# Attention step: the value product ahead of the router's logits, masked keys and values ahead of the normalisation chain

## What was changed

On TensorE the value product of pair k-1 (ps_w from vb and pwT) now stands ahead of the logits' matmuls of pair k-3 instead of behind them. On ScalarE the copy of the value product (aoT) goes ahead of the copy of the logits likewise. On VectorE the masked keys and values of the next pair (kvd) are built right behind the score subtraction, ahead of the residual sum h1 and its layer norm statistics and of the exponentials' sums, instead of behind these. No operation is added or left out.

```diff
--- before.py
+++ after.py
@@ -1081,12 +1081,6 @@
                             ins = t_.transpose(ps_h[u][:, D + c * P:D + (c + 1) * P],
                                        pr.rows[:, group(k - 3, u), c * P:(c + 1) * P], pr.ident)
                         ins.then_inc(pe_did["nT"], 1)
-                    for u in places:
-                        after(pe, act_did["nT"], k - 3, u)
-                        for c in range(DC):
-                            ins = t_.matmul(ps_h[u][:, D:D + E], nT[u][:, c, :], pr.wroute[:, c, :],
-                                            start=(c == 0), stop=(c == DC - 1))
-                        ins.then_inc(pe_did["logit"], 1)
                 if has(k - 1):
                     for u in places:
                         after(pe, act_did["wT"], k - 1, u)
@@ -1095,6 +1089,13 @@
                             ins = t_.matmul(ps_w[u][0:KV1, t * P:(t + 1) * P], vb[(k - 1) % 2][u][:, t, :],
                                             pwT[u][:, t].rearrange("p j s -> p (j s)"), start=True, stop=True)
                         ins.then_inc(pe_did["av"], 1)
+                if has(k - 3):
+                    for u in places:
+                        after(pe, act_did["nT"], k - 3, u)
+                        for c in range(DC):
+                            ins = t_.matmul(ps_h[u][:, D:D + E], nT[u][:, c, :], pr.wroute[:, c, :],
+                                            start=(c == 0), stop=(c == DC - 1))
+                        ins.then_inc(pe_did["logit"], 1)
                 for m in chosen_at(k - 1):
                     first, n = BATCHES[m]
                     out = rank[:, 0:2 * n * E].rearrange("p (b e) -> p b e", e=E)
@@ -1162,10 +1163,6 @@
                         ins.then_inc(act_did["nT"], 1)
                 if has(k + 1):
                     heads(k + 1, 1)
-                if has(k - 3):
-                    for u in places:
-                        after(act, pe_did["logit"], k - 3, u)
-                        a.copy(pr.logits[:, group(k - 3, u), :], ps_h[u][:, D:D + E]).then_inc(act_did["logit"], 1)
                 if has(k - 1):
                     for u in places:
                         after(act, pe_did["av"], k - 1, u)
@@ -1173,6 +1170,10 @@
                         for jp in range(2):
                             ins = a.copy(aoT[u][jp * KV1:(jp + 1) * KV1], pairs[:, jp])
                         ins.then_inc(act_did["ao"], 1)
+                if has(k - 3):
+                    for u in places:
+                        after(act, pe_did["logit"], k - 3, u)
+                        a.copy(pr.logits[:, group(k - 3, u), :], ps_h[u][:, D:D + E]).then_inc(act_did["logit"], 1)
                 if has(k - 2):
                     for u in places:
                         after(act, dve_did["shift"], k - 2, U2 - 1)
@@ -1311,6 +1312,10 @@
                                         nmax[:, u, :].unsqueeze(2).broadcast_to([P, TG * NKV, S]),
                                         ALU.subtract).then_inc(dve_did["sub"], 1)
                         next(route, None)
+                if has(k + 1):
+                    for u in places:
+                        heads(k + 1, u)
+                        next(route, None)
                 if norm:
                     for u in places:
                         after(dve, pool_did["res"], k - 3, u)
@@ -1336,10 +1341,6 @@
                         next(route, None)
                         after(dve, dve_did["sum"], k, u)
                         v.reciprocal(den[:, u, :], den[:, u, :]).then_inc(dve_did["rden"], 1)
-                        next(route, None)
-                if has(k + 1):
-                    for u in places:
-                        heads(k + 1, u)
                         next(route, None)
                 if norm:
                     after(dve, pool_did["rstd"], k - 2, U2 - 1)
```

## The program it belongs to

```python
qkv = jnp.einsum('sbh,oh->sbo', ln1, qkv_weight)          # 16 heads, 4 key/value heads, 16 wide
scores = jnp.einsum('bgqsd,bgtd->bgqst', qb, kb) * scale
scores = jnp.where(causal, scores, jnp.finfo(scores.dtype).min)
attn = jax.nn.softmax(scores, axis=-1)
ao = jnp.einsum('bgqst,bgtd->bgqsd', attn, vb)
...
h1 = hidden_states + jnp.einsum('sbh,oh->sbo', ao, proj_weight)
x = _layer_norm(h1, ln2_weight, ln2_bias).reshape(-1, H)
logits = x @ router_weight
...
top_p, top_i = jax.lax.top_k(jax.nn.softmax(logits, axis=-1), 2)
```

## The kernel as it stood

| | |
|---|---|
| median of 3 runs | 1348.78 us (1328.69 to 1353.56) |
| the profiled execution | 1348.76 us, span 1347.0 us |
| mean granted TensorE clock | 0.934 |
| busy share of the span: PE / DVE / ACT / POOL | 89% / 69% / 62% / 47% |
| score matmuls of `positions` (L1041) | first at 426.8 us, last at 795.4 us |

### Profiler output for the unedited kernel

The page is one execution under the profiler, slowest core; times in us unless marked ns, Lnnn a source line. Parts: engine busy times, 40 slices in busy tenths (PEclk is TensorE's granted clock), DMA queues, the critical chain, the costliest instruction groups (busy, mean ns, idle before and its releaser), DMA issues. The chain is left out here.

```text
span 1347.0 us, 25065 instructions
## 1 busy us (share of the span) xinstructions
PE 1204.3 (89%) x8253; PEld 1070.8 (79%) x8253; DVE 924.2 (69%) x2148; ACT 838.8 (62%) x1850; POOL 628.9 (47%) x578
## 2 busy tenths in 40 slices
PE   4599999999996998889888883789999999999995
PEld 2389999999995777777777762579999999899995
DVE  2556656565655779887789884687777777777773
ACT  1057766666665677676667662657776677666771
POOL 0011212121212345787778777545655556555556
PEclk9799999999998799898889886899999999999998
DMA  9633323233321122333334334567667777677760
GB/s 309 166 115 92 124 82 116 82 116 93 105 71 43 48 71 75 97 120 111 109 99 131 105 112 151 182 156 176 172 158 171 184 179 181 162 167 174 169 159 8
DMA packets 122108, 173.14 MB, mean 129 GB/s; under 512 B 16704, under 2 KB 93536, under 8 KB 121440
## 3 DMA queue, kind: packets, MB, share of 16 engines
q1 hardware_dynamic: 93376, 137.31, 33.0%
q0 software_dynamic: 28608, 34.26, 14.0%
HBM read 105.64 MB, written 69.52 MB: 130 GB/s over the span
## 5 line engine op out<-in xcount | busy, mean ns | idle before, releaser
L1459 POOL DMA_INDIRECT out_rows<-y,row x156 | 264.3, 1695 | 214.7 <-DVE y L1688 100.2
L1619 DVE TENSOR_TENSOR hl<-h,hh 128x512 fp32r<-128x512 f32 x156 | 108.0, 693 | 105.5 <-ACT h L1563 104.9
L162 PE MATMUL py<-w2h,hh 128*128 128x256 f32 x624 | 175.7, 282 | 1.7 <-DVE y L1688 1.1
L164 PE MATMUL py<-w2h,hl 128*128 128x256 f32 x624 | 175.4, 281 | 0.0
L163 PE MATMUL py<-w2l,hh 128*128 128x256 f32 x624 | 175.3, 281 | 0.0
L1021 POOL DMA_INDIRECT slot_rows<-kept,slot x112 | 114.8, 1025 | 32.7 <-issue 30.7
L162 PE MATMUL ph<-xh,w1h 128*128 128x512 f32 x312 | 127.7, 409 | 0.0
L1562 ACT ACTIVATE hh<-ph 128x512 fp32r<-128x512 f32 x156 | 97.7, 626 | 47.8 <-issue 43.5
L163 PE MATMUL ph<-xl,w1h 128*128 128x512 f32 x312 | 124.5, 399 | 0.0
L164 PE MATMUL ph<-xh,w1l 128*128 128x512 f32 x312 | 124.1, 398 | 0.0
L162 PEld LDWEIGHTS py<-w2h,hh 128*128 128x128 f32 x624 | 117.6, 188 | 3.6 <-issue 1.9
(11 more groups left out here) (289 smaller groups left out, 3622.8 us busy)
## 6 DMA issues: line engine op xcount, KB each, us to landing
xr<-slot_rows SPq DMA_DIRECT2D x39, 532.0 KB, 6.3
w1e<-in_moe_w SPq DMA_DIRECT2D x39, 512.0 KB, 3.4
w2e<-in_moe_w SPq DMA_DIRECT2D x39, 512.0 KB
x_rows<-x SPq DMA_DIRECT2D x64, 256.0 KB, 2.2
xg<-x_rows SPq DMA_DIRECT2D x64, 256.0 KB, 3.3
xT<-in_xT SPq DMA_DIRECT2D x32, 256.0 KB, 2.7
x<-in_x SPq DMA_DIRECT2D x32, 256.0 KB, 3.5
out_rows<-res SPq DMA_DIRECT2D x64, 128.0 KB, 2.2
```

The source lines that it names most:

```text
L162: nc.tensor.matmul(out, at_a(ah), at_b(bh), start=first, stop=False, skip_group_check=True)
L164: return nc.tensor.matmul(out, at_a(al), at_b(bh), start=False, stop=last, skip_group_check=True)
L1459: g.indirect_dma_start(out=out, out_offset=bass.IndirectOffsetOnAxis(ap=row[m % NR][:, t:t + 1], axis=0), in_=y[m % 2][:, t, :], in_offset ...
L1619: v.tensor_tensor(hl[m % 2][:, f, 0:n], h[:, f, 0:n], hh[m % 2][:, f, 0:n].bitcast(F32), ALU.subtract).then_inc(hl_did, 1)
```

## Timing with the edit

Faster: a run takes 2.8% less time than it did.

| | before | after |
|---|---|---|
| median | 1340.78 us (4 runs, 1328.69 to 1353.56) | 1301.87 us (4 runs, 1301.26 to 1304.57) |
| profiled execution | 1348.76 us, span 1347.0 us | 1301.76 us, span 1299.9 us |
| granted TensorE clock, whole span | 0.934 | 0.954 |
| score matmuls, first to last start | 426.8 to 795.4 us | 427.6 to 746.8 us |

The ratio is 0.9718, with a 95% interval of 0.9669 to 0.9766: faster by 2.8%. The forecast of 1331 us, 1308 to 1350, was too slow. The gain lies in the attention step: from the first score to the last the kernel took 368.6 us before and takes 319.2 us now, 49.4 us less, or 11.9 against 10.3 us for a step; the span as a whole fell by 47.1 us.

A forecast was written before the change was run, and what follows sets the result against it. TensorE was taken to bound about 11 slow attention steps (13 us gain), VectorE 21 fast ones (8 us); less 3 us for kvd's early place, 18 us in all gave 1331 us, 8 times in 10 between 1308 and 1350.

The forecast's parts named there:

- TensorE's idle time ahead of the logits: Attention step: value product fills TensorE's 1.2 us wait for nT; 13 us in 11 slow steps, 8 us in 21 fast.
- would rather cost, 3 us: VectorE's step: kvd built early stands ahead of h1 and the exponentials' sum, so 3 us come off the gain.
- only 0.4 us a step: Fast steps, clock 0.97: VectorE bounds and has 0.7 us in 20 to give, 0.4 us a step, 8 us.
- The clock was put at nothing in the sum: TensorE's clock: more gain possible if the fuller TensorE keeps it, less if it falls more often; no size given.
- The way to the other side: Attention loop: kvd's 1.36 us half unfilled, 0.7 us in each of 32 steps, 1371 us; slower by over 2%: 0.07.

## Afterwards

### Why the prediction was wrong

The cause of the result has two parts. The larger is that the masked keys and values (kvd) no longer run beside GpSimd's two large two-input operations, and it acts mostly through TensorE's clock; the smaller is the value product ahead of the logits, which makes the steps shorter. Together they took the kernel from 1340.8 to 1301.9 us. At the old place the two engines held each other up: a kvd product had a median of 1208 ns, at the new one 683 ns, and the tiny shift behind it fell from a median of 997 ns to 319. With the value product early in both, moving kvd took the kernel from 1335.9 to 1301.9 us, 34.0 us; with GpSimd's two operations cut to a sixteenth or less of their elements the same move was worth 2.5 us (1294.0 to 1291.5). Moved alone, in the order of the kernel before, kvd gave about 24 us (ratio 0.9820), the value product alone about 9 (ratio 0.9935).

The Trainium skill, SBUF — State Buffer, section "Who interferes with whom", says that a VectorE instruction with two SBUF inputs contends with a GpSimd instruction that reads SBUF, and that which of them was issued first decides who waits. The traces agree: kvd has two SBUF inputs and rose from 676 to as much as 1552 ns beside GpSimd's multiplication, and the multiplication itself rose from 1037 to as much as 1568 ns.

1. *TensorE's idle time ahead of the logits would be closed by the value product, worth 21 us: right in kind.* The wait of 1.2 us a step is gone. Alone, though, the early value product gave only 8.8 us of 1348.9, because its kernel ran at a lower granted clock, 0.925 to 0.931 over the span. The executions of the kernel before, 1328 to 1350 us, follow their granted clock with 12.8 us for 0.01; held against that line, the value product is worth about 19 us at equal clock, an estimate from these runs.

2. *kvd had to move only so that the scores should not wait for it, and would rather cost, 3 us: this step failed.* Moving kvd alone gave 24 us (ratio 0.9820 of 1348.9). Nearly all of it came with the clock, 0.948 to 0.954 over the span; by the same line 1 us is left at equal clock, and the regular steps stayed at 10.4 us. I priced kvd at 0.68 us from one row of the timeline, and that was nearly its shortest case: over the attention part the 64 of them had a mean of 1136 ns. The second product of the same pair, 1.6 us further down in the timeline, took 1.55 us.

3. *In the fast stretches VectorE was busy 19.30 of 20 us, so only 0.4 us a step could be had: this step failed with it.* I took a busy share for an amount of work, and from the fullest of five fast stretches; the other four showed 17.27 to 18.47 us. Part of those 19.30 us was VectorE held up inside its instructions. The regular steps at full clock went from 10.4 to 10.6 us down to 9.4 us, about 1.1 us each instead of 0.4, and the median of all steps at full clock fell by 0.7 us. That VectorE did not bind them shows in the halves: with the value product early and kvd still at 1207 ns the steps at full clock took 9.0 to 9.5 us, and with kvd at 684 ns but the value product late they stayed at 10.4.

4. *The clock was put at nothing in the sum: this step failed, and it is the largest miss.* The text named it only as something that might give more or take some. The profiled executions had 0.934 over the span before and 0.954 after, and at 12.8 us for 0.01 that is about 26 of the 47 us between their spans, an estimate from these runs. The granted clock was at its lower level, 0.5, which is 1.2 GHz, or on its way there (below 0.75) in 81 us of the steps before and in 19 after. That this time has a price of its own was shown by seven unread matmuls added in the gap, in the order of the kernel before: more work, none brought forward, and 1328.1 us, ratio 0.9903. With kvd late and the value product early, similar matmuls gave 19.1 us, while kvd stayed at 1208 ns. The trace of that kernel without them shows the order of events: VectorE, drawn out by GpSimd, was busy 1.97 and 1.86 us in two stretches of 2 us, TensorE only 0.74 and 0.70 us in the same ones; then the granted clock fell from 1.00 to 0.50.

The Trainium skill, TensorE: Matmul & The Clock Gate, section "What's actually happening", puts the clock down to how busy TensorE has been recently, with two levels, 1.2 and 2.4 GHz. The filled gaps agree: the low-clock time fell from 81 to 53 us in the one pair of kernels, from 102 to 24 us in the other.

5. *The way to the other side, kvd's 1.36 us ahead of h1 and of the sums going into the loop: it happened in part and did not decide.* TensorE now waits 12.9 us in 190 us for h1, a wait that had been 2.0 us in the whole attention part before. With GpSimd's operations cut, the regular steps at full clock took 8.9 to 9.1 us with kvd late and 9.4 us with kvd early, so the early place does cost some 0.4 us in such a step; the clock that it saves is worth more.

The two halves do not undo one another: the product of their ratios is 0.9756, and both together measured 0.9718. How the 34 us of kvd's place divide between longer VectorE work and the clock is known from two sides: filling the gaps gave back 19 of them at a cost of its own, and the difference in granted clock, 0.927 against 0.953, is worth about 33 by the line above. The first is a lower bound that was measured, the second an estimate. What stays open is why the clock falls where it does.

### What to carry to other kernels

Before an engine is called full, compare the shortest and the median duration of its operations of one shape; where the median is far above, look in the timeline for what runs on the other engine at that time, VectorE beside GpSimd first. Two-input operations of these two engines are best put at places of the step where the other one issues DMAs or waits, even where the dependences would rather have them elsewhere: here the new place cost some 0.4 us in a regular step, and the clock paid more than that back. And count the time at TensorE's lower clock on both sides: closing a gap of TensorE is worth more than the gap where its clock falls behind such gaps. Where executions of one kernel differ, set their times against their granted clocks before comparing two kernels.

### What the runs showed of the hardware that was not expected

- Operations of hardly any size were held as long as large ones: the shift, 128x2, took up to 1.00 us (shortest 0.14) and a routing operation of 128x64 took 1.06 us (shortest 0.23) beside GpSimd's 128x512 multiplication, which takes 1.04 us on its own. The small operation took about as long as the large one lasts. It goes the other way too: GpSimd's multiplication cut to 128x16 had a median of 228 ns with kvd elsewhere and of 674 ns beside kvd, whose products take 0.68 us.
- Unread matmuls made a kernel faster: seven of 128x256 in each step, 27.8 us of TensorE's busy time in the records of the attention part, and 1% off the whole.
- A shorter step can cost clock. With the value product early and kvd late the undisturbed steps fell from 10.4 us to as little as 9.0 us, and the low-clock time rose from 81 to 102 us; about half of what the shorter steps gave was gone again (8.8 us measured, about 19 at equal clock by the estimate above).
- The clock did not fall behind every gap. In the changed kernel TensorE was busy 8.78 of the 11 us from 588 us on and the clock stayed at 1.00; it was busy 8.78 of the 11 us from 671 us on, and the clock stood at 0.54 in the 3 us behind them. In the kernel before, the falls from 643 us on came every fourth step (643, 691, 739 and 787 us), and four steps are one batch of the routing; no run tells whether the routing has a part in it.
